# A transformer layer pair on eight cores: the opening of the program written in another order

## The chip, the cores and the metric

The kernel runs on the 8 cores of one Trainium2 chip. Every core runs the same program on two of the sixteen sequences and holds all the weights; the cores don't talk to each other. The time is device microseconds of the slowest core.

## The reference

An attention block and a feed-forward block, each between two normalisations, on x of shape (16, 1024, 256), in float32:

```python
x = x + layernorm(attention(layernorm(x)))      # 16 heads of 16, causal softmax
x = x + layernorm(ffn(layernorm(x)))            # 256 -> 1024 -> 256, relu

def ffn(x):                                     # weights of -1, 0, 1
    Wq1, Wq2 = quantize(W1), quantize(W2)       # clip(round(W / (mean|W| + 1e-5)), -1, 1)
    return relu(x @ Wq1.T + b1) @ Wq2.T + b2
```

## The kernel before

**The program.** Four segments run one after the other: `opening` (the first sequence's normalisation, queries, keys, values and the first scores' maxima), `first` and `last` (trips over the four head groups of a sequence, mixed with the dense work of the next or of the one before), and `closing`. Each is a list of items such as `("qk", 0, 1, 0)`. Every engine walks the same list and takes from it what is its own, so the order of the list is the order on each engine, and each engine is in order. `OPENING` is written out by hand; the trips are laid out by `trip` from `PLAN`, whose numbers are slots: one slot for each score product of a key tile (`st`).

**Chunks, groups, stacks.** A sequence has 1024 rows in two chunks of 512. The sixteen heads go in four groups of four; group 4 of the opening is group 0 of the first trip. Scores are made in bfloat16 from three terms of a float32 number: HI, MID and LO. `qk` makes queries (w = 0) or keys (w = 1) of a chunk on PE; ScalarE takes the high term, VectorE the rest, ScalarE the middle term from it, and VectorE the low term (`ql`). Twelve parts are then copied by DMA into `qst` and `kst` (the stacks), so that one matmul of 96 rows adds up six pairs of terms. A thirteenth DMA fills in three more rows with zeros. There are two slots of stacks, for even and odd groups. Rows 96 to 127 of both slots hold factors for the causal mask (`spread`).

**Maxima.** `s` items are score products made only for their row maxima: 11 for chunk 0, 27 for chunk 1 of a group, each reduced by VectorE (`pm`). `split` and `nm` split the maxima into three terms and transpose them; SP writes them (`nmT`) into the query stack, and only then can the `st` products of that chunk be made, whose exponentials ScalarE takes (`probs`). `pv` multiplies these by the values.

**Values.** `v` makes the values of two row tiles on PE in twelve matmuls. VectorE adds the bias on the way to `vst`, and POOL copies one head group at a time to `v` (`vcopy`). The same buffers hold raw weights before: `vst` the qkv and out weights, `y`, `hat_y` and `r` those of the feed-forward, whose sums of absolute values ScalarE takes (`gsum`) for the scale `gamma`.

**Banks.** Results of PE on the side of VectorE go around a ring of four banks in the opening and the first trip (`ring_d0` to `ring_d2` and `facc`), of three after it; the scores around three (`ring_a`). Each segment starts its ring at bank 0, and its first uses wait until everything of the segment before has been taken (`free`, `wait_a_free`). `warm` items are matmuls whose result nobody reads.

**Queues.** All DMAs but a few are issued by SP, in order. The opening's SP program is: x chunk 0, weights of q and k, x chunk 1, `load_weights` (the rest of the weights, at L831 and after), stacks of chunk 0 and 1, chunk 0's maxima (`stack_max`), stacks of group 1. POOL issues the other stack parts (`HW_STACKS` says how many are SP's).

Of the kernel before, what the change touches and what calls it, by code (L numbers as in the profile page):

```python
# [39 lines left out]
P = 128  # L40
# [34 lines left out]
HW_STACKS = 7  # L75
HW_STACKS_1 = 10
# [18 lines left out]
WARM = (75, 30, 40, 36, 2)  # L95
# [11 lines left out]
        ("scores", 0, 1): (-4, 9, 8, 13),  # L107
# [8 lines left out]
        ("qk", 1): (10, 13, 26, 28),  # L116
# [9 lines left out]
        ("vcopy", -1): (-20,),  # L126
# [188 lines left out]
def unit_steps(units):  # L315
# [14 lines left out]
    ("warm", 3), ("split", 4, 0), ("nm", 4, 0), ("gsum", 0), ("gsum", 1), ("s0", 0), ("s0", 1), ("s0", 2), ("gsum", 2),  # L330
    ("s0", 3), ("v", 3), ("s0", 4), ("vcopy", 0), ("warm", 4), ("s0", 5), ("warm", 4), ("s0", 6), ("warm", 4), ("s0", 7),
    ("vcopy", 1), ("warm", 4), ("s0", 8), ("gamma",), ("warm", 4), ("s0", 9), ("vcopy", 2), ("warm", 4), ("s0", 10),
    ("warm", 4), ("s0", 11), ("warm", 4), ("s0", 12), ("warm", 4), ("s0", 13), ("warm", 4), ("s0", 14), ("warm", 4),
    ("s0", 15), ("warm", 4), ("s0", 16),
# [23 lines left out]
def transformer_block(nc, x, w_qkv, b_qkv, w_out, b_out, w1, b1, w2, b2, out):  # L358
# [36 lines left out]
    def counted(what, item, name):  # L395
# [8 lines left out]
        if what == "d_take":  # L404
            return item[1:] if kind == "lo" else item if kind in ("v", "s", "nm", "ot", "o", "gamma") else None
# [21 lines left out]
    class Segment:  # L427
# [39 lines left out]
        def place(self, what, item, buffers):  # L467

            return self.index[what][item] % buffers
# [14 lines left out]
    with ctx:  # L484
# [339 lines left out]
        def _(sp):  # L824
# [5 lines left out]
            def load_weights():  # L830
                for part in (1, 2):  # L831
                    load_qkv(part, qkv_loaded)
# [707 lines left out]
```

## Time and profile before

| | |
|---|---|
| time, median of 3 runs | 424.49 us (423.97 to 425.68) |
| profiled execution | 424.79 us, span of its slowest core (core 1) 423.2 us |
| spans of the cores | 417.4 to 423.2 us |
| busy share, core 1 | PE 90%, VectorE (DVE) 77%, ScalarE (ACT) 63%, GpSimd (POOL) 42% |
| chain that ended last | PE 58%, VectorE 11%, SP's queue 9%, issue 7%, POOL 6% |

Spans and times in rows are microseconds from the first instruction of the core. A clock of 1.00 is 2.4 GHz for PE, 0.50 is 1.2 GHz. A timeline row gives start, duration, engine, line, operation, output and inputs, the count of the like instructions merged in it, and in brackets how long the engine was idle before it and what ended that.

### The profile page before, as it was taken

What the parts mean: (1) busy time and instruction counts of PE and PEld (TensorE: products, weight loads), DVE (VectorE), ACT (ScalarE), POOL (GpSimd) and SP (SyncE); (2) the same over time, 40 slices, a digit from 0 to 9 for tenths busy, and PEclk for the clock granted to TensorE, in tenths of its full rate; (3) what the DMA queues carried; (4) which work ended last, traced back from release to release, by engine and by line L of the source; (5) the groups of instructions that cost most, each with busy time, mean ns of one, the idle gap of its engine ahead of it and who ended that gap; (6) DMA issues with size and microseconds to landing.
All of it is one profiled execution on the core that took longest, in us unless ns stands there. A gap on an engine that the chain in (4) does not pass through costs nothing.

```text
span 423.2 us, 10933 instructions; the slowest of 8 cores (417.4 to 423.2 us)
## 1 busy us (share of the span) xinstructions
PE 381.6 (90%) x2943; PEld 231.2 (55%) x2943; DVE 327.7 (77%) x705; ACT 267.6 (63%) x586; POOL 178.9 (42%) x274
## 2 busy tenths in 40 slices
PE   6678789999999999999998989999999998797991
PEld 6566444444346455433574445656666652287891
DVE  2969886899999768798878888898877856466663
ACT  1534047766977686686658875855666758648761
POOL 5790215286885624302215634114543335514342
PEclk9989969999999999999999999999999999998997
DMA  6753270022121002202230131024201000100011
GB/s 171 213 119 84 59 184 15 0 77 79 29 58 54 21 8 83 67 1 81 78 102 0 28 87 41 3 78 121 61 3 50 2 3 2 51 2 0 3 51 50
DMA packets 27826, 23.49 MB, mean 56 GB/s; under 512 B 6474, under 2 KB 27402, under 8 KB 27770
## 3 DMA queue, kind: packets, MB, share of 16 engines
q1 hardware_dynamic: 27418, 22.34, 18.8%
q8 instruction: 28, 0.46, 0.5%
q0 software_dynamic: 352, 0.46, 0.5%
q14 instruction: 28, 0.23, 0.2%
HBM read 7.74 MB, written 2.10 MB: 23 GB/s over the span
## 4 chain that ended last, share of the span: by engine, by line
PE 58%; DVE 11%; SPq 9%; issue 7%; POOL 6%; DMA 4%; ACT 4%; DVEq 0%; ACTq 0%; POOLq 0%
PE acc L1378 11%; PE ring_a L1362 11%; PE ring_d L1399 10%; SPq L809 8%; PE ring_a L1493 5%; PE facc L1508 5%; PE ring_d L1322 4%; DVE pm L1170 3%; DMA qst<-factors 3%; PE ring_d L1455 3%; DVE stats L1292 2%; PE facc L1399 2%; POOL rstd L1018 2%; PE ring_d L1439 2%; DMA bqk_col<-L_attn_b_qkv 2%
## 5 line engine op out<-in xcount | busy, mean ns | idle before, releaser
L1077 ACT ACTIVATE probs<-ring_a 128x512 f32<-128x512 f32 (+3 forms) x384 | 168.9, 493 | 83.7 <-PE ring_a L1362 82.3
L1170 DVE TENSOR_REDUCE pm<-ring_d 128x1 f32<-128x512 f32 (+3 forms) x256 | 157.6, 653 | 19.5 <-PE ring_d L1399 18.2
L1362 PE MATMUL ring_a<-qst,kst 99*128 99x512 bf16 (+3 forms) x384 | 120.2, 332 | 3.2 <-ACT probs L1077 2.7
L1399 PE MATMUL ring_d<-kst,qst 128*128 128x128 bf16 (+4 forms) x491 | 93.5, 276 | 9.5 <-DMA qst<-factors 3.3
L1004 POOL TENSOR_SCALAR_AFFINE_SELECT probs<-probs 128x512 f32<-128x512 f32 x64 | 42.3, 662 | 96.3 <-ACT probs L1077 95.4
L1378 PE MATMUL acc<-probs,v 128*17 128x512 f32 (+3 forms) x768 | 80.4, 491 | 0.2
L1399 PEld LDWEIGHTS ring_d<-kst,qst 128*128 128x128 bf16 (+1 forms) x491 | 38.3, 99 | 54.1 <-issue 41.4
L1362 PEld LDWEIGHTS ring_a<-qst,kst 99*128 99x128 bf16 x384 | 36.0, 98 | 43.9 <-issue 33.4
L1170 DVE TENSOR_REDUCE pm<-facc 128x1 f32<-128x512 f32 (+3 forms) x48 | 31.5, 656 | 5.3 <-PE facc L1399 5.1
L1508 PE MATMUL facc<-w2T,h_hi 128*128 128x256 f32 x128 | 30.8, 322 | 3.5 <-DVE h_lo L699 3.0
L677 ACT ACTIVATE r<-ring_a,b_col 128x256 f32<-128x256 f32 x54 | 22.6, 469 | 17.4 <-PE ring_a L1493 16.9
L1015 POOL TENSOR_SCALAR var<-mv 128x2 f32<-128x2 f32 (+1 forms) x20 | 6.4, 321 | 59.5 <-DVE mv L1299 59.3
L699 DVE TENSOR_TENSOR h_lo<-r,h_hi 128x512 fp32r<-128x512 f32 x32 | 24.5, 765 | 5.8 <-ACT h_hi L691 5.6
L1508 PEld LDWEIGHTS facc<-w2T,h_hi 128*128 128x128 f32 x128 | 20.8, 192 | 9.2 <-issue 7.8
L1378 PEld LDWEIGHTS acc<-probs,v 128*17 128x17 f32 x768 | 13.0, 95 | 23.4 <-issue 21.7
L1508 PE MATMUL facc<-w2T,h_lo 128*128 128x256 f32 x128 | 25.5, 280 | 0.0
L1292 DVE BATCH_NORM_STATS2 stats<-y 128x6 f32<-128x256 f32 x48 | 17.9, 416 | 4.8 <-POOL y L712 3.3
L1399 PE MATMUL facc<-kst,qst 128*128 128x128 bf16 (+4 forms) x85 | 18.5, 289 | 1.6 <-DMA qst<-factors 1.0
L1018 POOL TENSOR_TENSOR rstd<-var,half_neg 128x2 f32<-128x2 f32 (+1 forms) x22 | 19.8, 900 | 0.0
L1508 PEld LDWEIGHTS facc<-w2T,h_lo 128*128 128x128 f32 x128 | 19.7, 190 | 0.0
L689 POOL CAST h_hi<-r 128x512 fp32r<-128x512 f32 x16 | 10.2, 639 | 21.4 <-ACT r L677 14.2
L1341 PE MATMUL ring_a<-ident_bf 128*128 128x128 bf16 x205 | 16.4, 241 | 2.3 <-POOL ident_bf L939 2.3
(174 smaller groups left out, 604.3 us busy)
## 6 DMA issues: line engine op xcount, KB each, us to landing
qst<-qc SPq DMA_DIRECT2D x93, 64.0 KB, 3.1
kst<-kc SPq DMA_DIRECT2D x92, 64.0 KB, 3.0
xin<-x SPq DMA_DIRECT2D x4, 512.0 KB, 5.1
xin<-x SPq DMA_DIRECT2D x2, 1024.0 KB, 6.3
out<-y SPq DMA_DIRECT2D x3, 512.0 KB, 3.4
y<-L_ffn_W SPq DMA_DIRECT2D x1, 1024.0 KB, 9.6
vst<-L_attn_W_qkv SPq DMA_DIRECT2D x6, 128.0 KB, 6.3
hat_y<-L_ffn_W SPq DMA_DIRECT2D x1, 512.0 KB, 10.4
```

The source lines that it names most:

```text
L677: op = nc.scalar.activation(dst, src, ACT.Relu, bias=bias)
L699: ops.tensor_tensor(h_lo[:, u % HB, :, :], r[:, u % RB, :, :], h_hi[:, u % HB, :, :].bitcast(F32), ALU.subtract).then_inc(h_lo_done, 1)
L809: eng.dma_start(dst, src[heads, term, cols]).then_inc(done, 16)
L1004: nc.gpsimd.affine_select(out=diag, in_=diag, compare_op=ALU.is_ge, fill=0.0, base=0, pattern=[[0, GROUP], [1, P]], channel_multiplier=-1) ...
L1018: nc.gpsimd.tensor_tensor(rstd[:, e, 0:t], var[:, e, 0:t], half_neg[:, 0:t], ALU.pow).then_inc(ln_sems["rstd"][k], 1)
L1077: nc.scalar.activation(probs[seg.step(g, s) % PT][:, j, off:BANK], bank[:, off:BANK], ACT.Exp, scale=SCALE).then_inc(a_taken, 1)
L1170: nc.vector.tensor_reduce(pm[:, k0 // BANK, i, js[0]:js[-1] + 1], bank[:, 0:w * len(js)].rearrange("p (j w) -> p j w", w=w), AX_X, ALU.max ...
L1292: op = nc.vector.bn_stats(stats[:, e, i, :], src[:, t0 + i, :])
L1362: nc.tensor.matmul(bank[:, off:BANK], kst[g % 2][0:ROWS, j, P * kt:P * (kt + 1)], qst[g % 2][0:ROWS, c, j, off:BANK], start=True, stop=Tru ...
L1378: mm = nc.tensor.matmul(acc[QUAD * j:QUAD * j + HD + 1, off:BANK], v[:, kt, GROUP * (g % NG) + j, 0:HD + 1], probs[seg.step(g, s) % PT][:, ...
L1399: mm = nc.tensor.matmul(bank[:, n * w + x0:n * w + x1], qst[g % 2][0:rows, i // CT, j, P * (i % CT):P * (i % CT + 1)], kst[g % 2][0:rows, ...
L1508: mm = nc.tensor.matmul(facc[:, D * t:D * (t + 1)], h[:, u % HB, i, P * t:P * (t + 1)], w2T[:, f, :], start=(f == 0 and n == 0 and t == 0) ...
```

## The change

- **Stacks by parts.** `HW_STACKS` goes. `first_stacks` issues each of the twelve parts as soon as its term exists: SP the high and low terms (8 parts), POOL the middle ones (4).
- **Loads.** w1 is loaded by SP behind chunk 0's stacks, after POOL's stacks of that chunk have landed; the first half of w2 and b1 behind chunk 1's stacks, the second half of w2 and b2 behind chunk 0's maxima. Each load has its own semaphore. Values' weights (part 2) come ahead of part 1's.
- **Order.** Chunk 0's maxima stand among the query, key and value products of chunk 1; chunk 1's statistics come later; 6 instead of 17 of chunk 1's maxima products are in the opening, the other 21 go into slots 0 to 13 of the first trip. `gsum` 2, `gamma` and three `vcopy` go there too, and `qk` 1 starts at slots 13 and 14 instead of 10 and 13.
- **Engines.** In the opening ScalarE takes the values (without bias) and POOL adds the bias in `vcopy`. VectorE spreads the factors to stack slot 0 only, and SP copies them to slot 1. ScalarE runs a one-element Exp first.
- **Rings go on.** A segment starts its ring where the one before stopped, if the sizes agree, and waits only for the last user of the bank.

```diff
-HW_STACKS = 7
-HW_STACKS_1 = 10
+SYNC_STACKS = (((2, 0), (4, 0), (5, 0), (0, 1), (3, 1), (4, 1), (0, 0), (2, 1)),) * 2
+POOL_STACKS = (((3, 0), (1, 0), (5, 1), (1, 1)),) * 2
-WARM = (75, 30, 40, 36, 2)
+WARM = (112, 24, 64, 12, 8)
-        ("scores", 0, 1): (-4, 9, 8, 13),
+        ("scores", 0, 1): (0, 13, 13, 14),
-        ("vcopy", -1): (-20,),
+        ("gsum", 2): (3,),
+        ("gsum", 3): (5,),
+        ("gamma",): (6,),
...
-            return self.index[what][item] % buffers
+            return (self.index[what][item] + self.start(what)) % buffers
...
+        def last_user(self, what, item, buffers):
+
+            n = self.index[what][item]
+            if n >= buffers:
+                return self, list(self.index[what])[n - buffers]
...
+        def first_stacks(eng, seg, c, stacks, done):
+
+            waited = set()
+            for n, w in stacks:
+                term = PAIRS[n][w]
+                if (term, w) not in waited:
+                    if term == HI:
+                        eng.wait_ge(hi_done, seg.done("hi", "qk", 0, c, w))
+                    elif term == MID:
+                        eng.wait_ge(qm_done, seg.done("ql", "ql", 0, c, w))
+                    else:
+                        eng.wait_ge(ql_done, seg.done("ql", "ql", 0, c, w))
+                    eng.nop(nofuse=True)
+                    waited.add((term, w))
+                stack_part(eng, 0, c, 2 * n + w, done)
...
-                    stack(seg, NG, 0, 0, HW_STACKS)
-                    stack(seg, NG, 1, 0, HW_STACKS_1)
+                    first_stacks(sp, seg, 0, SYNC_STACKS[0], first_stacked[0])
+
+                    sp.wait_ge(pool_stacked[0], 16 * len(POOL_STACKS[0]))
+                    sp.dma_start(y[:, :, :], w1.rearrange("(t p) d -> p t d", p=P)).then_inc(ffn_loaded[0], 16)
+                    first_stacks(sp, seg, 1, SYNC_STACKS[1], first_stacked[1])
+
+                    sp.wait_ge(factors_spread[0], 2)
+                    sp.dma_start(kst[1][ROW_MAX:P], kst[0][ROW_MAX:P]).then_inc(factors_spread[1], 16)
+                    sp.dma_start(qst[1][ROWS:P], qst[0][ROWS:P]).then_inc(factors_spread[1], 16)
+                    sp.dma_start(raw_w2[0], w2[0:P, :]).then_inc(ffn_loaded[1], 16)
+                    sp.dma_start(b1_col[:, :], b1.rearrange("(c p) -> p c", p=P), allow_slow_non_contiguous=True).then_inc(ffn_loaded[1], 16)
                     stack_max(seg, NG, 0)
+                    sp.dma_start(raw_w2[1], w2[P:2 * P, :]).then_inc(ffn_loaded[2], 16)
+                    sp.dma_start(b2_row[:, :], b2.partition_broadcast(P)).then_inc(ffn_loaded[2], 16)
...
+            act.wait_ge(const_pool, 4)
+            nc.scalar.activation(gpart[:, 0:1], neg_round[:, 0:1], ACT.Exp)
...
+                        act.wait_ge(d_full, seg.done("d", *item))
+                        nc.scalar.activation(vst[:, 2 * u:2 * u + 2, :], ring_d[seg.place("d", item, DR[seg.name])][:, :].rearrange("p (t d) -> p t d", t=2),
+                                             ACT.Copy).then_inc(v_taken, 1)
```

How the order moves, at three places. On PE, the maxima products of chunk 0 (outputs from `kst0,qst0`) before, behind the last value product, with the bank that each writes:

```order
L1322 MATMUL ring_d2<-wqkv_hi,xT_lo 128x256 x2
L1399 MATMUL facc<-kst0,qst0 128x128 x4
L1399 MATMUL ring_d0<-kst0,qst0 128x128 x4
L1399 MATMUL ring_d1<-kst0,qst0 128x128 x4
L1399 MATMUL ring_d2<-kst0,qst0 128x256
L1399 MATMUL ring_d2<-kst0,qst0 128x128
```

And now, behind the query product of chunk 1 (`xT_lo,wqkv_hi` is its last third) and around the key product; what PE waits for stands in brackets:

```order
L1529 MATMUL ring_d2<-xT_lo,wqkv_hi 128x512
L1473 MATMUL facc<-kst0,qst0 128x128 [waits d_taken,const_dve,factors_spread0,first_stacked0,pool_stacked0]
L1473 MATMUL facc<-kst0,qst0 128x128 x3
L1473 MATMUL ring_d0<-kst0,qst0 128x128 [waits d_taken]
L1473 MATMUL ring_d0<-kst0,qst0 128x128 x3
L1473 MATMUL ring_d1<-kst0,qst0 128x128 [waits d_taken]
L1473 MATMUL ring_d1<-kst0,qst0 128x128 x3
L1529 MATMUL ring_d2<-xT_hi,wqkv_hi 128x512 [waits d_taken,hi_done]
```

The first three maxima products stand ahead of the key product, and that needs the bank (`ring_d2`) of the query product again.

On ScalarE, the end of the opening before: the high and middle terms of chunk 1, the three sums of the feed-forward weights, then the first exponentials:

```order
L1101 ACTIVATE qc<-ring_d,bqk_col 128x512
L1101 ACTIVATE kc<-facc,bqk_col 128x512
L1108 ACTIVATE qc<-rest 128x512
L1108 ACTIVATE kc<-rest 128x512
L1053 ACTIVATE att,gpart<-y 128x2048
L1053 ACTIVATE att,gpart<-hat_y 128x1024
L1053 ACTIVATE att,gpart<-r 128x1024
L1077 ACTIVATE probs<-ring_a 128x512 x4
```

And now:

```order
L1173 ACTIVATE qc<-ring_d,bqk_col 128x512
L1173 ACTIVATE kc<-ring_d,bqk_col 128x512
L1180 ACTIVATE qc<-rest 128x512
L1180 ACTIVATE kc<-rest 128x512
L1125 ACTIVATE att,gpart<-y 128x2048
L1117 ACTIVATE vst<-ring_d 128x512 x3
L1125 ACTIVATE att,gpart<-hat_y 128x1024
L1117 ACTIVATE vst<-ring_d 128x512
L1149 ACTIVATE probs<-ring_a 128x512 x4
L1125 ACTIVATE att,gpart<-r 128x1024
```

The values stand between the sums, and the last sum behind the first four exponentials.

On SP, around chunk 0's maxima (`nmT`) before, from the last parts of chunk 1's stacks to the first of group 1's (`qst1`, `kst1`):

```order
L809 DMA qst0<-qc 16x4x512
L809 DMA kst0<-kc 16x4x512
L879 DMA qst0<-nmT 3x16x128
L809 DMA qst1<-qc 16x4x512
L809 DMA kst1<-kc 16x4x512
```

And now:

```order
L842 DMA kst0<-kc 16x4x512
L960 DMA kst1<-kst0 32x4096
L961 DMA qst1<-qst0 29x4096
L962 DMA hat_y<-L0_ffn_W2 128x1024
L963 DMA b1_col<-L0_ffn_b1 128x8x1
L915 DMA qst0<-nmT 3x16x128
L965 DMA r<-L0_ffn_W2 128x1024
L966 DMA b2_row<-L0_ffn_b2 128x256
L842 DMA qst1<-qc 16x4x512
```

Four DMAs stand between the stacks and the maxima, and two between the maxima and group 1's stacks.

## Rows read from the trace of the kernel before

**Rows 1.** The list of cores: span and mean granted clock.
```profile
core 1: 423.2 us, clock 0.976
core 2: 417.4 us, clock 0.979
core 3: 422.3 us, clock 0.976
```

**Rows 2.** Timeline of core 1 around the start of the first trip.
```profile
43.95 0.87 SPq L879 DMA_DIRECT2D qst<-nmT  x1
55.54 1.22 PE L1399 MATMUL ring_d<-kst,qst 96*128 96x256 bf16 x5 [1.53 <-DVE pm L1170]
63.45 0.76 SPq L801 DMA_DIRECT2D qst<-factors  x1
66.45 0.73 SPq L879 DMA_DIRECT2D qst<-nmT  x1
68.88 0.38 PE L1362 MATMUL ring_a<-qst,kst 99*128 99x512 bf16 x1
```

**Rows 3.** Timelines of PE on core 3 (first row) and core 2 (second).
```profile
67.72 0.38 PE L1362 MATMUL ring_a<-qst,kst 99*128 99x512 bf16 x1 [1.16 <-DMA qst<-nmT]
66.20 0.38 PE L1362 MATMUL ring_a<-qst,kst 99*128 99x512 bf16 x1
```

**Rows 4.** The chain on core 3: start, duration, what.
```profile
64.41 3.17 DMA qst<-nmT
```

**Rows 5.** The chain that ended last, on core 1: start, duration, what.
```profile
28.24 2.56 PE facc L1455 x6
30.80 4.55 PE ring_d L1322 x36
40.90 1.28 DVE pm L1170 x2
62.89 1.61 PE ring_d L1455 x6
```

**Rows 6.** Timeline of core 1, the opening.
```profile
8.68 1.28 ACT L773 ACT_TABLE_LOAD   x1 [8.68 <-POOL shift L1021]
9.97 2.07 ACT L773 ACTIVATE hat_x<-xin,shift,rstd 128x256 f32<-128x256 f32 x4
10.91 0.58 SPq L839 DMA_DIRECT2D hat_y<-L_ffn_W  x1
10.95 0.90 DVE L748 CAST wqkv_hi<-vst 128x128 fp32r<-128x128 f32 x4 [3.91 <-DMA bqk_col<-L_attn_b_qkv]
11.96 1.22 DVE L751 TENSOR_TENSOR wqkv_lo<-vst,wqkv_hi 128x128 fp32r<-128x128 f32 x4
14.59 6.81 SPq L841 DMA_DIRECT2D b_row<-L_ffn_b  x1
16.55 2.36 DVE L1153 COPY kst<-factors 32x4096 bf16<-32x4096 bf16 x2
18.83 3.85 DVE L1153 COPY qst<-oT 32x4096 bf16<-32x4096 bf16 x2
25.08 1.00 DVE L785 TENSOR_TENSOR kc<-rest,kc 128x512 bf16<-128x512 f32 x1
25.97 0.70 PE L1455 MATMUL ring_d<-xT_hi,wqkv_hi 128*128 128x512 f32 x2 [2.53 <-ACT xT_hi L1091]
33.07 1.90 ACT L1053 ACTIVATE att<-y 128x2048 f32<-128x2048 f32 x1
33.88 1.28 DVE L1247 TENSOR_TENSOR vst<-ring_d,bv_row 128x512 f32<-128x512 f32 x2
```

**Rows 7.** DMA issues: KB each, median us from issue to landing.
```profile
kst<-kc SPq DMA_DIRECT2D x92, 64.0 KB, 3.0
y<-L_ffn_W SPq DMA_DIRECT2D x1, 1024.0 KB, 9.6
```

**Rows 8.** Windows of core 1: length, busy of PE, PEld, DVE, ACT, POOL, granted clock, DMA share, GB/s.
```profile
28.00:31.00 3.00, 3.00 (x9) 2.39 (x8) 0.75 (x1) 0.79 (x2) 2.85 (x6) 0.50 0.89 183
```

More of the change, by code:

```diff
@@ L404, in counted @@
         if what == "d_take":
+            if kind == "v" and name == "opening":
+                return None
             return item[1:] if kind == "lo" else item if kind in ("v", "s", "nm", "ot", "o", "gamma") else None
@@ L579, in transformer_block @@
         qk_loaded = sem("qk_loaded")
+        v_loaded = sem("v_loaded")
         qkv_loaded = sem("qkv_loaded")
-        ffn_loaded = sem("ffn_loaded")
+        o_loaded = sem("o_loaded")
+        ffn_loaded = [sem(f"ffn_loaded{i}") for i in range(1 + DK)]
         const_pool = sem("const_pool")
@@ L584, in transformer_block @@
         factors_made = sem("factors_made")
-        factors_spread = sem("factors_spread")
+        factors_spread = [sem(f"factors_spread{i}") for i in range(2)]
         wqkv_split = [sem(f"wqkv_split{part}") for part in range(3)]
@@ L654, in wait_a_free @@
         def wait_a_free(eng, seg, claim):
-            n = seg.index["a_claim"][claim]
-            if n < AR:
-                need(eng, a_taken, seg.base["a_act"])
-                need(eng, a_taken_dve, seg.base["a_dve"])
-            else:
-                wait_a_taken(eng, seg, *list(seg.index["a_claim"])[n - AR])
+            last = seg.last_user("a_claim", claim, AR)
+            if last:
+                wait_a_taken(eng, last[0], *last[1])
         def relu(eng, seg, item):
@@ L1046, in work @@
                     kind, *key = item
-                    if kind == "gsum":
+                    if kind == "v" and seg.name == "opening":
+                        u, = key
+                        if u == 0:
+                            for part in range(3):
+                                act.wait_ge(wqkv_split[part], WQKV_SPLIT[part])
+                        elif u == TT // 2 - 1:
+                            act.wait_ge(wo_split, 2)
+                        act.wait_ge(d_full, seg.done("d", *item))
+                        nc.scalar.activation(vst[:, 2 * u:2 * u + 2, :], ring_d[seg.place("d", item, DR[seg.name])][:, :].rearrange("p (t d) -> p t d", t=2),
+                                             ACT.Copy).then_inc(v_taken, 1)
+                    elif kind == "gsum" and key[0] <= DK:
                         i, = key
-                        act.wait_ge(ffn_loaded, FFN_LOADS)
+                        act.wait_ge(ffn_loaded[i], FFN_LOADS[i])
                         need(act, gamma_step, i)
@@ L1234, in work @@
                         add_ql(dve, nc.vector, seg, item)
-                    elif kind == "v":
+                    elif kind == "v" and seg.name != "opening":
                         u, = key
-                        if seg.name == "opening":
-                            if u == 0:
-                                for part in range(3):
-                                    dve.wait_ge(wqkv_split[part], WQKV_SPLIT[part])
-                            elif u == TT // 2 - 1:
-                                dve.wait_ge(wo_split, 2)
-                        elif u == 0:
+                        if u == 0:
                             need(dve, v_copied, seg.ia * NG)
@@ L1314, in _, with wait_d_free @@
             pe.wait_ge(const_pool, N_CONST)
+            def wait_d_free(seg, item):
+                last = seg.last_user("d", item, DR[seg.name])
+                if last and last[0].name == "opening" and last[1][0] == "v":
+                    pe.wait_ge(v_taken, last[1][1] + 1)
+                elif last:
+                    pe.wait_ge(d_taken, last[0].done("d_take", *last[1]))
             def rows_product(bank, i, lhs_hi, lhs_lo, cols, w_hi, w_lo, f0, lo_taken):
```

95 lines of the change are left out of this document (55 added, 40 removed), and 16 rows, old and new, of the table OPENING.

## The prediction

> **What bounds the kernel now.** The page gives PE as the busiest engine, but the change touches only what happens before the first trip through the layers, so I read the list of cores first, then the chain that ended last, then the timeline of the first 70 us with its windows, and last SP's queue on three cores.
>
> The cores finish 5.8 us apart [rows 1], though they run the same program, and most of that is made early. The common mark that I use is PE's first score product of head group 0 against chunk 1 (the first of the `st` steps that needs chunk 1's maxima). It starts at 68.88 on core 1, the slowest and the one of the page, at 67.72 on core 3 and at 66.20 on core 2 [rows 2, 3]. Core 2 is 2.7 us ahead at the mark and 5.8 ahead at the end; core 3 is 1.2 ahead and 0.9 ahead at the end. So time won before the mark is carried to the end at about one for one, with a scatter of a us or more.
>
> Before the mark, the chain of core 1 runs through VectorE more than through PE: the weight split that waits for the bias columns (10.95), the rests and parts of chunk 0's queries and keys, the maxima at 0.64 us each (two in 1.28), then PE's products [rows 5, 6]. What the reader is to see is that the engines take turns: PE makes the value products while VectorE waits, then VectorE takes the maxima while PE idles or runs warm-up products. On core 1 the maxima of chunk 0 reach SP at 43.95, which I call T0. Behind T0 stands a second chain: SP issues the maxima, then 24 stack DMAs, two fills and two loads of x, and is through at 64.21; only then can it issue chunk 1's maxima. On core 1 these come later (66.45), so SP is idle for 2.2 us; on core 3 they are issued at 64.41, straight after the last fill, and PE waits 1.16 us for them [rows 2 to 4]. SP's queue is thus almost as long as VectorE's work.
>
> **The change, part by part, by a walk through the opening.** The first 10.9 us stay: the bias columns land then in both orders, and VectorE's split ends at 13.18 [rows 6]. The dummy Exp takes the table load of 1.28 us off ScalarE's path, so hat_x is made from 8.68 to 10.75 and its transposes could start about 1.3 us sooner; 37 more warm-up products before them take some of that back. But the query product waits for the split in any case, and starts at 13.4.
>
> From there the durations are those of the rows: six products of 512 columns 1.6 us at full rate, twelve of 256 columns 1.5 (36 in 4.55), a maximum 0.64, the spread of one stack's factors (2.36 + 3.85)/2 = 3.1 [rows 5, 6]; about 0.1 to 0.15 us for each hand-over, as between the timeline's rows. Chunk 0's key product ends at 16.75. With chunk 1's statistics put behind the low parts of xT, and ScalarE's norms of chunk 1 and the spread put behind the query and key parts, VectorE makes the last key part at 20.0, where it ended at 26.08. Spread of slot 0 alone to 23.1; norms of chunk 1 to 21.2, transposes, chunk 1's query product at 23.2, first maxima product at 25.2 (it stood behind the value products, which end at 35.35). Its stacks are there: SP and POOL issue a part as soon as it exists, the last at 20.6, and a stack DMA lands 3.0 us after its issue [rows 7].
>
> Then products and maxima alternate, and the ring of four banks decides. Chunk 1's key product needs the query's bank, whose rest VectorE takes after two maxima: 27.85 (28.24 before, so nearly all of the lead is spent on maxima). The first value product needs the key's bank: 31.3. ScalarE sums w1 from 31.95 to 34.05 and takes value products from 34.1 in place of VectorE's adds (two in 1.28). The third value product starts at 35.5, the last maximum ends at 38.1, the split of the maxima and their transposition add 1.8 as before (42.17 to 43.95): T0 = 39.9 if PE keeps its full rate, 4.0 earlier.
>
> It will hardly keep it. Before, PE had idled for 2.53 us when it resumed at 25.97, and in the 3 us from 28 its granted clock was 0.50, that is 1.2 GHz [rows 6, 8]; a key product took 2.56 there, for 1.6 at 2.4 GHz [rows 5]. The new order leaves gaps of 1.6 us before the key product and 0.9 before the first value product. I take one such spell, over the key product: +1.1, T0 = 41.0. Bounds: 39.9 with none; 43.9 if the spell lasts over three value products too, each 1.5 made 2.6, less what lay in waits.
>
> Behind T0: VectorE has 27 maxima of chunk 1, 17.3 us; with four short steps for gamma and 1.8 for the split and the transposition the maxima reach SP 19 to 20 us after T0. SP needs longer: 64.21 - 43.95 = 20.26, and the change puts two loads there that were issued in the opening, the second half of w2 (its first half took 0.58 to issue [rows 6]) and b2_row, 0.6 each with the gap: 21.4. The issue at T0 + 21.5 and 3.3 us to PE (64.41 to 67.72) give the mark at T0 + 24.8 = **65.8**: 3.1 earlier than on core 1, 1.9 earlier than on core 3.
>
> Nothing is counted for these. The copy of the factors to slot 1 by two DMAs: SP issues them after chunk 1's last stacks, at about 35, 5 us before T0, and group 1's maxima need them after the mark; without that cover they cost 1.2. POOL's adds of the bias in place of plain copies: one stands before the first trip, the rest before groups that start later. POOL's splits, done by about 28.6, before ScalarE's first value at 34.1. The wait for POOL's chunk 0 stacks ahead of w1: behind it on SP stand chunk 1's stacks, whose first part exists 2.5 us later. If w1 needs its 9.6 us again [rows 7], the first value is taken 1.2 later and T0 is up to 0.7 later. The rings that go on: at the first trip's start PE waited 1.53 us for a maximum [rows 2]; that lies within VectorE's chain and gives way to SP's. At the later trips I count nothing.
>
> Core 1 would end at 423.2 - 3.1 = 420.1, core 3 at 422.3 - 1.9 = 420.4. The slowest decides, and the run is 1.6 us longer than the span (424.79 against 423.2): **422.0**, against 424.79 of the profiled run and 424.49 of the median, 0.6% less.
>
> **A rule weighed.** The row shows that PE, idle for 2.5 us, fell to 1.2 GHz shortly after it had resumed [rows 6, 8]. The Trainium skill, "TensorE: Matmul & The Clock Gate", section "Part 1: The HAM clock gate", says that an idle stretch puts the array back to half rate and sustained work releases it. By that rule the new order, which mixes small maxima products and waits into the large ones, pays more than the sum counts; by the row, one spell, the sum is 422.0; by the rule, with no release until the value products are through, it is the first rival's 424.9. The trace agrees that a gap can cost a spell; how long one lasts here no run has shown yet.
>
> **Rivals.** *Half rate through the values* (no change). The gaps near 26 and 30 us keep PE at 1.2 GHz from the key product to the third value product: T0 = 43.9, the mark at 68.7, and the run at 424.6 (core 1 alone; 424.9 by core 3, whose mark would be 1 us later). For it: the spell at 28 in the run before. Against: the value products stand close together from 31.3 on, and the old ones, 36 products in 4.55, ran at nearly the full rate.
>
> *SP blocks at a moved load* (slower). Before, b2_row held SP for 6.81 us behind b1_col and the halves of w2 [rows 6]. Now it stands behind chunk 0's maxima and the second half of w2, and 28 issues and chunk 1's maxima stand behind it. Held as long, the mark moves 6.2 us, to 72.0, and the run to 428.2; it turns the gain into a loss once SP is held for over 2.8 us more. Against: far fewer bytes are in flight there. The skill, "DMA: Bandwidth & Descriptors", section "Queues, rings and completion order", has each DMA engine take the descriptors of one ring in order; by that rule the maxima's own 12 KB also stand behind the first half of w2 and b1_col's 4-byte pieces. The trace has no such pair by itself; a late landing there is covered by six maxima, 3.9 us.
>
> *More than the sum.* PE keeps its rate: T0 = 39.9, mark 64.7, run 420.9; a spread over the cores as before takes it to 419.5.
>
> **How the numbers follow.** Forecast 0.45 (421.2 to 423.0), more 0.20 (419.3 to 421.2), half rate 0.22 (423.2 to 425.5), SP blocked 0.13 (425.5 to 428.5). Leaving out the last and a thin lower end gives 419.3 to 425.6; the forecast's own range is 421.2 to 423.0. A change under 0.5% of the median, 2.1 us, can't be told from none here: faster means below 422.4. That is all of "more" and some two thirds of the forecast: 0.50; the rest of the forecast, the half-rate case and the mild end of the last are the same: 0.40; slower 0.10.
>
> **What would show it.** Right: no table load after shift; last key part of chunk 0 near 20; first maxima product near 25; T0 between 40 and 42; chunk 1's maxima issued straight behind the last fill, with PE waiting for them; the mark near 66. Wrong: T0 at 43 or later with a clock of 0.50 over the value products; a DMA issue of several us on SP after T0; VectorE, not SP, last before the mark; or a mark that is early and a lead that is gone by the middle of the run.

## The result: slower, and the profile after

The changed kernel takes **434.0 us** (median), the kernel before 424.78 in the same comparison: the ratio is 1.0205, with a 95% interval of 1.0166 to 1.0243. The median is over four executions; in one of them (463.25 us) the cores 4 to 7 show a lower clock, and the ratio is over the other three, whose median is 433.6. The prediction was 422.0 us. The profiled execution took 434.39 us, 9.6 more than that of before.

The list of cores of the changed kernel answers to [rows 1]; all eight are late by about as much.

```profile
core 1: 432.5 us, clock 0.964
core 2: 430.9 us, clock 0.972
core 3: 430.8 us, clock 0.965
```

The opening of core 1 in the timeline (start, duration, engine, line, operation, and in brackets the idle time ahead and what ended it) answers to [rows 6]:

```profile
6.50 1.41 DVE L1357 BATCH_NORM_STATS2 stats<-xin 128x6 f32<-128x256 f32 x4 [4.42 <-DMA xin<-x]
10.37 2.07 ACT L806 ACTIVATE hat_x<-xin,shift,rstd 128x256 f32<-128x256 f32 x4 [7.32 <-POOL shift L1070]
21.94 0.69 DVE L818 TENSOR_TENSOR kc<-rest,kc 128x512 bf16<-128x512 f32 x1 [0.23 <-ACT kc L1180]
22.67 1.22 DVE L1224 COPY kst<-factors 32x4096 bf16<-32x4096 bf16 x1
27.46 0.40 PE L1473 MATMUL facc<-kst,qst 128*128 128x128 bf16 x4
34.15 1.90 ACT L1125 ACTIVATE att<-y 128x2048 f32<-128x2048 f32 x1
41.85 0.22 DVE L1268 COPY nmT<-facc 48x128 bf16<-48x128 bf16 x1 [0.54 <-PE facc L1481]
```

No table load stands behind the shift, the last key part comes at 22.6 where it came at 26.08, the first product for the maxima at 27.5, and T0 (SyncE issues chunk 0's maxima) is 42.15 where it was 43.95. Up to here the order of the prediction's walk holds, with the last key part 2.6 us and the first maxima product 2.3 us later than it has them. On this core x0 (chunk 0 of x) landed 1.7 us later than before, which is most of that. Then the same timeline shows this:

```profile
36.42 0.59 SPq L960 DMA_DIRECT2D kst<-kst  x1
37.05 0.75 SPq L961 DMA_DIRECT2D qst<-qst  x1
37.86 0.52 SPq L962 DMA_DIRECT2D hat_y<-L_ffn_W  x1
38.42 0.71 SPq L963 DMA_DIRECT2D b_col<-L_ffn_b  x1
42.15 5.70 SPq L915 DMA_DIRECT2D qst<-nmT  x1
47.90 0.49 SPq L965 DMA_DIRECT2D r<-L_ffn_W  x1
54.11 1.06 ACT L1125 ACTIVATE att<-hat_y 128x1024 f32<-128x1024 f32 x1 [14.07 <-DMA b_col<-L_ffn_b]
55.16 0.58 ACT L1117 ACTIVATE vst<-ring_d 128x512 f32<-128x512 f32 x1
55.89 0.58 PE L1473 MATMUL ring_d<-kst,qst 96*128 96x512 bf16 x1 [13.44 <-ACT vst L1117]
56.58 0.69 DVE L1241 TENSOR_REDUCE pm<-ring_d 128x1 f32<-128x512 f32 x1 [12.95 <-PE ring_d L1473]
75.73 0.75 SPq L915 DMA_DIRECT2D qst<-nmT  x1
78.10 0.38 PE L1435 MATMUL ring_a<-qst,kst 99*128 99x512 bf16 x1
```

ScalarE stands for 14.07 us at its second sum (`gsum` 1, over the first half of w2, tile `hat_y`). Its semaphore also counts b1_col. Behind it in ScalarE's order is the last value tile, behind that TensorE's third product of chunk 1's maxima, which needs its bank, and behind that VectorE: three engines idle together from 44 to 54 us. SyncE at the same time is held for 5.70 us at the maxima, for 0.87 before [rows 2]. On the eight cores these are 9.9 to 14.2 us for ScalarE and 2.2 to 5.8 for SyncE. The mark comes at 78.10, 9.2 us later than in [rows 2], and the run is 9.6 later: here nearly the whole loss is made.

In the chain that ended last on core 1 the whole gap is one piece (start, duration, what; first row). The list of landings (KB each, us from issue to landing) has w1 land faster than in [rows 7] (6.4 us for 9.6), and b1_col as late as the chain:

```profile
38.42 15.25 DMA b_col<-L_ffn_b
```
```profile
y<-L_ffn_W SPq DMA_DIRECT2D x1, 1024.0 KB, 6.4
b_col<-L_ffn_b SPq DMA_DIRECT2D x1, 4.0 KB, 15.3
```

The windows of core 1 (length, busy of PE, PEld, DVE, ACT, POOL, granted clock, DMA share, GB/s) show that it isn't a matter of bandwidth:

```profile
36.00:38.00 2.00, 2.00 (x18) 1.82 (x18) 1.22 (x3) 1.10 (x4) 1.76 (x2) 1.00 1.24 195
42.00:44.00 2.00, 0.45 (x2) 0.04 (x1) 1.35 (x3) 0.00 (x0) 0.00 (x0) 0.86 0.08 25
44.00:46.00 2.00, 0.00 (x0) 0.00 (x0) 0.00 (x0) 0.00 (x0) 0.00 (x0) 0.50 0.06 25
46.00:48.00 2.00, 0.00 (x0) 0.00 (x0) 0.00 (x0) 0.00 (x0) 0.00 (x0) 0.50 0.07 29
48.00:50.00 2.00, 0.00 (x0) 0.00 (x0) 0.00 (x0) 0.00 (x0) 0.00 (x0) 0.50 0.53 139
```

From 42 to 48 us the mean busy share of the 16 DMA engines is 0.06 to 0.08, about one engine of sixteen. The clock falls to 0.50 (1.2 GHz) while TensorE idles; before, it stood there from 28 to 31 us [rows 8].

Two marks help to read all runs: T0, and SyncE's issue of chunk 1's maxima of the same group. Both are taken on every core of each profiled execution. The means over eight cores, with the range of T0, and the span of the slowest core (us):

| kernel | T0 | T0 to chunk 1's maxima | these to the end | mean span | slowest |
|---|---|---|---|---|---|
| before | 43.8 (42.7 to 44.5) | 21.3 | 355.7 | 420.8 | 423.2 |
| after | 41.7 (39.8 to 43.7) | 32.1 | 357.1 | 430.9 | 432.5 |

The change wins 2.1 us up to T0, loses 10.8 between the two maxima and 1.4 behind them. The experiments go after the second and then the third figure.

### The profile page after: what moved, and what is told of

Same layout as the page of the kernel before. It is cut to its first block, busy times and chain, and to the rows that moved or that the text cites. A ratio compares the mean times of both kernels' runs of the same rounds, so it can differ in the third digit from the quotient of the medians.

```text
span 432.5 us, 10995 instructions; the slowest of 8 cores (429.3 to 432.5 us)
## 1 busy us (share of the span) xinstructions
PE 379.8 (88%) x2966; PEld 231.7 (54%) x2966; DVE 322.9 (75%) x699; ACT 269.7 (62%) x591; POOL 179.8 (42%) x275
## 4 chain that ended last, share of the span: by engine, by line
PE 65%; DVE 9%; DMA 6%; issue 6%; ACT 4%; SPq 4%; POOL 4%; ACTq 0%; DVEq 0%; POOLq 0%
PE acc L1451 13%; PE ring_a L1435 12%; PE ring_d L1473 12%; PE ring_a L1567 6%; PE facc L1582 5%; DMA b_col<-L_ffn_b 4%; PE ring_d L1529 3%; SPq L842 3%; PE ring_d L1395 3%; PE facc L1473 2%; PE ring_d L1513 2%; DVE pm L1241 2%; DVE stats L1357 2%; DMA qst<-factors 2%; POOL rstd L1067 1%
## 5 line engine op out<-in xcount | busy, mean ns | idle before, releaser
L1473 PE MATMUL ring_d<-kst,qst 96*128 96x512 bf16 (+4 forms) x484 | 93.4, 279 | 20.9 <-ACT vst L1117 13.4
L1053 POOL TENSOR_SCALAR_AFFINE_SELECT probs<-probs 128x512 f32<-128x512 f32 x64 | 42.2, 662 | 97.9 <-ACT probs L1149 97.3
L1473 PEld LDWEIGHTS ring_d<-kst,qst 96*128 96x128 bf16 (+1 forms) x484 | 38.0, 98 | 65.7 <-issue 53.4
L1582 PEld LDWEIGHTS facc<-w2T,h_hi 128*128 128x128 f32 x128 | 20.6, 190 | 9.0 <-issue 7.6
```

The lines of the kernel that those rows point to most:

```text
L1053: nc.gpsimd.affine_select(out=diag, in_=diag, compare_op=ALU.is_ge, fill=0.0, base=0, pattern=[[0, GROUP], [1, P]], channel_multiplier=-1) ...
L1473: mm = nc.tensor.matmul(bank[:, n * w + x0:n * w + x1], qst[g % 2][0:rows, i // CT, j, P * (i % CT):P * (i % CT + 1)], kst[g % 2][0:rows, ...
L1582: mm = nc.tensor.matmul(facc[:, D * t:D * (t + 1)], h[:, u % HB, i, P * t:P * (t + 1)], w2T[:, f, :], start=(f == 0 and n == 0 and t == 0) ...
```

## The experiments

**First theories.** A: ScalarE's wait for b1_col, 1024 pieces of 4 bytes, is the loss, since the chain and the wait both name it. B: SyncE's block at the maxima is. C, the rival to both: neither, but the order itself or the half clock behind the gap. Four kernels.

`e1_wait_moved` (b1_col is counted by the semaphore of the third sum):
```
-  ..., FFN_LOADS = ..., (16, 16 * 2, 16 * 2)
+  ..., FFN_LOADS = ..., (16, 16, 16 * 3)
-  sp.dma_start(b1_col[:, :], ...).then_inc(ffn_loaded[1], 16)
+  sp.dma_start(b1_col[:, :], ...).then_inc(ffn_loaded[2], 16)
```


> The changed kernel with one wait moved: the load of b1_col is issued at the same place, ahead of the maxima, but ScalarE waits for it at its third sum (the second half of w2) and no longer at its second. Theory A (the 9.5 us are ScalarE's wait of 14.07 us at the second sum, with v 3 and TensorE's scores behind it): the wait is gone, the mark comes 8 to 10 us earlier, 423 to 426 us. Theory B (the loss is SyncE, held 5.70 us at the transfer of the maxima behind the 1024 pieces): that block stays, and the maxima land 4.8 us later than with the 0.87 us of before, so the kernel keeps half of the loss, 427 to 430 us. Theory C (the order of the opening itself, or the half clock after it): no change, 432 to 435 us.

Measured: 1.0208 of before (1.0183 to 1.0233). The gain that A expects is missing, and so is B's half of it. ScalarE still stands at the same sum on core 1, for 11.37 us, now put down to `hat_y` itself, which has that semaphore for itself here and lands 13.9 us after its issue: 512 KB in whole rows are as late as the small pieces.

```profile
hat_y<-L_ffn_W SPq DMA_DIRECT2D x1, 512.0 KB, 13.9
```

`e2_whole_rows`:
```
-  sp.dma_start(b1_col[:, :], b1.rearrange("(c p) -> p c", p=P), ...)...
+  sp.dma_start(b1_col[:, :], b1.rearrange("(p c) -> p c", p=P))...
```


> The changed kernel with one load in another shape: b1_col is filled by 128 pieces of 32 bytes, a partition's eight values side by side, where it was 1024 pieces of 4 bytes; the place, the bytes and the waits stay. (The values of b1 then stand in another order, so that part of the computation is changed.) Theories A and B alike: the landing falls from 15.3 us to 3 to 6 us, the wait at the second sum to under 4 us, SyncE's block at the maxima to under 1.5 us, and the time to 420.5 to 424 us. Theory C: 432 to 435 us although the wait is gone. If the landing stays over 10 us, it is not the number of pieces that makes it long, and the time stays at 432 to 435 us.

Measured: 1.0292 (1.0253 to 1.0330). SyncE is no longer blocked at the maxima (0.83 us), so B falls too, but ScalarE waits 15.89 us on core 1 for 128 pieces. The number of pieces doesn't make the landing long.

`e3_scalar_queue` (the load of b1_col behind ScalarE's dummy Exp, on its queue; waited for at the third sum):


> The changed kernel with the load of b1_col issued by ScalarE, on its own queue, as its second instruction (after the dummy Exp, near 3 us) and waited for at the third sum. Theories A and B: neither the wait nor the block on SyncE's queue is left, 420.5 to 424 us; if the pieces slow the first tile of x, which lands in these microseconds, up to 1.5 us more. Theory C: 432 to 435 us.

Measured: 1.0268 (1.0250 to 1.0287). b1_col isn't on SyncE's queue at all. The timeline of core 1 in this run:

```profile
37.12 0.74 SPq L961 DMA_DIRECT2D qst<-qst  x1
37.91 0.53 SPq L962 DMA_DIRECT2D hat_y<-L_ffn_W  x1
54.70 1.06 ACT L1125 ACTIVATE att<-hat_y 128x1024 f32<-128x1024 f32 x1 [14.54 <-DMA hat_y<-L_ffn_W]
```

`hat_y` needs 16.7 us. Whoever is waited for, the data come at 50 to 56 us in these four kernels. That e2 and e3 are slower still than the changed kernel is not explained: their SyncE, not held, issues the second half of w2 sooner (43.15 in e3 for 47.90), but no run tests whether that matters.

`e4_before_b1_moved` (before, with b1_col issued just ahead of `stack_max(seg, NG, 0)` and waited for at the second sum):


> The kernel before with only the load of b1_col moved, from behind the weights (13.28 us) to just ahead of the transfer of the first maxima, with a semaphore of its own that the second sum waits for, as in the changed kernel. Theory A: issued near 40.2 us it lands near 55 us, ScalarE stands at the second sum until then with v 3 behind it, and the kernel is 6 to 10 us slower than before, 431 to 435 us. Theory B: only the block of the maxima, 4 to 5 us, 428 to 430 us. Theory C: no change, 424 to 426 us; it may even gain, since b2_row no longer blocks SyncE for 6.81 us in the opening.

Measured: 1.0002 (0.9984 to 1.0020). On core 1 b1_col is issued at 38.93 and ScalarE goes on at 41.38, 2.45 us later:

```profile
38.93 0.57 SPq L915 DMA_DIRECT2D b_col<-L_ffn_b  x1
41.38 1.06 ACT L1056 ACTIVATE att<-hat_y 128x1024 f32<-128x1024 f32 x1 [7.70 <-DMA b_col<-L_ffn_b]
```

The same small pieces at the same time are quick where one thing is not ahead of them. A and B are out; I had named the releaser that the profile shows last, and not what it had waited behind.

**Theory D.** What stands ahead of `hat_y` on SyncE in the four slow kernels and neither in before nor in e4 is L961, the copy of the query factors to slot 1: 29 partitions (99 to 127) of 8 KB. The list of DMA packets of the changed kernel on core 1 from 43 to 48 us:

```profile
DMA packets 17, 0.14 MB, mean 28 GB/s; under 512 B 0, under 2 KB 0, under 8 KB 0
q1 hardware_dynamic: 17, 0.14, 6.6%
```

17 packets of 8 KB in 5 us, 0.29 us each, with 6.6% of sixteen engines, or 1.06 engines: they go one after another on a single one. At that rate 29 of them are 8.5 us, an estimate. The copy of the key factors ahead of it has 32 partitions, and in its window (36 to 38 above, with other transfers in flight) the share is 1.24. The Trainium skill, "DMA: Bandwidth & Descriptors", section "Why a DMA increments its semaphore by 16 and not by 1", says that a DMA uses the largest number of engines up to 16 that divides the outermost size on both sides, and gives 127 partitions as a case of one engine; by that rule 29 partitions run on one and 32 on sixteen. The trace agrees, with 1.06 engines for the 29. By the same rule the 128 partitions of `hat_y` have a share on every engine, the busy one too.

`f1_rows_split` (the two waits for the copies go from 32 to 80 with it):
```
-  sp.dma_start(qst[1][ROWS:P], qst[0][ROWS:P]).then_inc(factors_spread[1], 16)
+  for first, end in ((P - 16, P), (P - 24, P - 16), (P - 28, P - 24), (P - 29, P - 28)):
+      sp.dma_start(qst[1][first:end], qst[0][first:end]).then_inc(factors_spread[1], 16)
```


> The changed kernel with the copy of the query factors to slot 1 (29 partitions of 8 KB) issued as four transfers of 16, 8, 4 and 1 partitions; nothing else. Theory D, formed after the first four runs: the 29 pieces run on one DMA engine, one after another, and everything issued behind them has a share on that engine (the first half of w2, b1_col, the maxima). Then the first half of w2 and b1_col land in under 6 us, ScalarE's wait at the second sum falls from 14 us to under 4, TensorE's gap from 13.4 us to under 3, SyncE's block at the maxima to under 1.5 us, the mark comes near 66 to 69 us, and the time is 421 to 425 us. Theory C (the order itself or the half clock): 432 to 435 us. Theory A in what is left of it (b1_col is slow by itself, 11 us as before): the wait stays at 8 us or more, 428 to 432 us.

Measured: 1.0039 (1.0021 to 1.0057). 1.7 of the 2.05% are gone with this one edit; C is refuted for the bulk. Core 1 of this run:

```profile
38.25 0.56 SPq L963 DMA_DIRECT2D hat_y<-L_ffn_W  x1
42.49 0.84 SPq L915 DMA_DIRECT2D qst<-nmT  x1
45.46 1.06 ACT L1126 ACTIVATE att<-hat_y 128x1024 f32<-128x1024 f32 x1 [5.08 <-DMA b_col<-L_ffn_b]
```

ScalarE's wait is 2.0 to 6.7 us over the cores, more than D's "under 4", and the median of 427.6 us is above D's 421 to 425: the loads are now issued behind four copies.

`f2_loads_first` (the first half of w2 and b1_col ahead of the two copies; the copy stays):


> The changed kernel with the first half of w2 and b1_col issued ahead of the two copies of the factors; the copy of 29 partitions stays one transfer. Theory D: the second sum no longer waits (the two land in under 6 us), v 3 and the maxima of chunk 1 go on, but the maxima of chunk 0, the second half of w2, b2_row and the stacks of group 1 still stand behind the one busy DMA engine until near 48 us. If ScalarE's wait is what costs, most of the loss is gone, 423 to 427 us; if the maxima and stacks cost as much, 428 to 432 us. Theory C: 432 to 435 us.

Measured: 1.0192 (1.0162 to 1.0223), from two executions of 433.5 and 434.5 us, above the 428 to 432 that D allows. ScalarE's wait is under 2 us on all cores, and the loss is nearly whole. Core 5, the slowest:

```profile
45.46 0.81 SPq L915 DMA_DIRECT2D qst<-nmT  x1
57.42 0.59 PE L1435 MATMUL ring_a<-qst,kst 99*128 99x512 bf16 x1 [8.86 <-DMA qst<-nmT]
```

The maxima take 12 us from issue to TensorE, for 3.2 before [rows 4]. So the copy has two victims, the sum and the maxima, and the second alone keeps nearly all of the loss in the time. On the mean of the cores it is less: 28.0 us from T0 to chunk 1's maxima, for 32.1 with both and 21.3 before. No run leaves the first alone.

`f3_before_copies` (before, with VectorE's spread for slot 0 only and the two copies ahead of `stack_max(seg, NG, 0)`):


> The kernel before with one part of the change alone: VectorE spreads the factors into slot 0 only (3.1 us less of its work in the opening), and SyncE copies them to slot 1 by the same two transfers, just ahead of the first maxima. w2 and b1_col are loaded early there, so no sum waits. Theory D: the maxima and group 1's stacks stand behind the 29 pieces for about 9 us; the mark moves by 3 to 6 us and the time is 427 to 431 us, slower, although VectorE has less to do. Without D the time is 421.5 to 425 us.

Measured: 1.0038 (1.0019 to 1.0058), the low end of what D expects: VectorE has less to do and T0 is 1.0 us earlier, but from T0 to chunk 1's maxima the mean goes from 21.3 to 23.9. D's 3 to 6 us at the mark are missed: SyncE issues chunk 1's maxima 1.6 us later on the mean. With the loads out of its way, as here, the same copy costs 2.6 us of that stretch, for the 10.8 of the change.

`f4_split_and_loads` (f1, with the second half of w2 and b2_row ahead of the maxima):


> As f1_rows_split, and the second half of w2 and b2_row are issued ahead of the maxima of chunk 0, where SyncE is idle, so that two issues less (1.15 us) stand between these and the maxima of chunk 1. Theory D with SyncE's queue as the chain behind T0: up to 1.2 us faster than f1_rows_split, 420 to 424 us. If VectorE's chain is the longer one: the same as f1_rows_split within 0.5 us. Theory C: 432 to 435 us.

Measured: 1.0071 (1.0044 to 1.0099), no gain: SyncE's two issues are not what is left.

**What is left.** With the copy mended the kernel should be at 422, and f1 is some 4 us above (1.0039 of 424.8 is 426.4). Theory E: ScalarE's rest of a wait. F: x0's landing, 4.6 to 7.6 us after the start, another core each time.

`g1_loads_first_32` (the copy with 32 partitions, as that of the key factors, and both copies behind the loads of w2's first half and b1_col, here written in short):
```
+  ... loads of raw_w2[0] and b1_col ...
   sp.dma_start(kst[1][ROW_MAX:P], kst[0][ROW_MAX:P])...
-  sp.dma_start(qst[1][ROWS:P], qst[0][ROWS:P])...
-  ... loads of raw_w2[0] and b1_col ...
+  sp.dma_start(qst[1][ROW_MAX:P], qst[0][ROW_MAX:P])...
+  sp.wait_ge(factors_spread[1], 32)
   stack_max(seg, NG, 0)
```


> The changed kernel with the first half of w2 and b1_col issued ahead of the copies of the factors, and the copy of the query factors as one transfer of 32 partitions (the three rows of maxima with it, which the maxima and the fill overwrite later), waited for ahead of the maxima of chunk 0. Theory D: no one-engine transfer is left, and the two loads have 4 us until the second sum. Theory E (what is left of the loss in the run with four transfers is ScalarE's wait of 2.0 to 6.7 us at the second sum): that wait falls under 2 us on all cores, the maxima of chunk 1 follow those of chunk 0 by 21 to 22.5 us on the slowest cores (23.5 to 26.2 there), and the time is 422 to 424.5 us. Theory F (what is left is x0: it lands 4.6 to 7.6 us after the start, another core each time, and the new order hands that on to the maxima, so that the slowest core decides): 425 to 427.5 us, with the slowest core the one whose x0 lands last.

Measured: 1.0001 (0.9983 to 1.0020): the whole loss against before is gone. ScalarE waits 0 to 2.8 us, and the stretch behind T0 is 20.6 on the mean, both nearly as E has it, but E's 422 to 424.5 us are missed (425.6), which leaves the kernel in F's 425 to 427.5; yet the slowest core (3) isn't the one with the last x0, as F would have it. One likely cause is this kernel's own wait, which holds the maxima; core 3:

```profile
40.80 0.22 DVE L1269 COPY nmT<-facc 48x128 bf16<-48x128 bf16 x1 [0.54 <-PE facc L1482]
45.32 0.88 SPq L915 DMA_DIRECT2D qst<-nmT  x1
```

`g2_all_loads_first` (g1, with the second half of w2 and b2_row ahead of that wait):


> As g1_loads_first_32, and the second half of w2 and b2_row are issued ahead of the maxima of chunk 0 too. If SyncE's queue is the chain behind T0, as the prediction had it, 0.6 to 1.2 us faster than g1_loads_first_32; if VectorE's maxima are, the same within 0.5 us.

Measured: 1.0001 (0.9981 to 1.0021), the same; T0 is 0.9 later and the stretch behind it 1.0 shorter.

`g4_before_x_late` and `g5_x_late` (before, and g1, with `load_x(seg, (0,))` and `load_x(seg, (1,))` exchanged):


> The kernel before with the loads of the two chunks of x exchanged: chunk 0 comes about 1.5 to 2 us later on every core. Theory F says of the order of before that it hides a late chunk 0 (cores with 4.6 and with 6.95 us to its landing reached T0 within 0.5 us of each other): T0 moves by less than 0.7 us and the time by less than 0.7 us, 425 to 426.5. If it doesn't hide it: 1.5 to 2 us slower.

> As g1_loads_first_32 with the two chunks of x exchanged in the same way. Theory F: the new order starts its whole chain with chunk 0, so T0 moves by nearly all of the 1.5 to 2 us, and the time by 1 to 2.5 us against g1_loads_first_32. Without F: the same as g1_loads_first_32 within 0.5 us.

Measured: 1.0076 (1.0054 to 1.0098) and 1.0166 (1.0140 to 1.0191). The exchange delays x0 by 4.7 us on the mean in before and by 4.4 in g1, not by 2, so F's numbers can't be held against it. T0 moves by 3.7 in before (43.8 to 47.5) and by 5.8 in the new order (43.3 to 49.1), there by more than x0 itself, so the exchange moves something else too. The new order is the more sensitive, but before doesn't hide a late x0 either. F stays half open.

`h1_copies_early` (g1, with the two copies right behind chunk 0's stacks, ahead of w1, so that its wait is met long before):


> As g1_loads_first_32, with the two copies of 32 partitions issued where SyncE idles, after chunk 0's stacks and ahead of w1 (near 25.5 us), so that they have landed long before the maxima of chunk 0; the first half of w2 and b1_col stay behind chunk 1's stacks. Theory G: what the prediction missed beside the one-engine copy is nothing of the order itself; g1_loads_first_32 waited 2 to 4.5 us with the maxima in hand for its copies. Then T0 is 40 to 42 us, SyncE issues the maxima within 0.4 us of VectorE's last copy, the mark comes 2 to 3 us earlier, and the time is 421.5 to 424 us, as forecast. Theory F (x0's landing handed on): T0 is 2 us later on the cores whose x0 lands after 6 us, the slowest core is one of them, and the time is 424 to 426 us. If the lead is lost later in the run whatever T0 is: 425 to 426 us with T0 early on all cores.

`h2_loads_behind_w1` (h1, with w2's first half and b1_col behind w1):


> As h1_copies_early, and the first half of w2 and b1_col are issued right behind w1, ahead of chunk 1's stacks. ScalarE's wait of 1.4 to 2.8 us at the second sum goes to 0; if it still held the third value product and with it the maxima behind it, 0.5 to 1.5 us faster than h1_copies_early. If the three quarter MB more in flight delay w1 (6.4 us to land) or chunk 1's stacks, 0.5 to 2 us slower.

`h3_all_behind_w1` (h2, with w2's second half and b2_row there too):


> As h2_loads_behind_w1, with the second half of w2 and b2_row behind w1 too: two issues less, 1.0 us, between the maxima of chunk 0 and those of chunk 1 on SyncE. If SyncE's queue ends last before the mark, as the prediction had it, 0.5 to 1.0 us faster than h2_loads_behind_w1; if VectorE's maxima do, no change; if the bytes in flight hold chunk 1's stacks up, slower.

Measured: 1.0007 (0.9982 to 1.0032), 1.0000 (0.9984 to 1.0017) and 1.0006 (0.9983 to 1.0029): all the same as before. Here SyncE issues chunk 0's maxima 0.1 us after VectorE's copy of them ends, and ScalarE waits under 1.9 us in h1 and not at all in h2. Chunk 1's maxima are issued up to 1.9 us after VectorE's copy in h1 and up to 3.3 in h2, so that SyncE's queue ends last on most cores, as the prediction has it; in h3, with two issues less, SyncE follows VectorE by 0.1 us on all cores, but the stretch behind T0 is 21.7 on the mean, no shorter. T0 still varies, in h1 from 40.5 to 46.3. The windows of core 2 (T0 40.46) and of core 4 (T0 46.26) of h1:

```profile
26.00:42.00 16.00, 11.33 (x86) 9.09 (x84) 11.31 (x23) 7.27 (x12) 7.11 (x13) 1.00 0.66 159
```
```profile
26.00:42.00 16.00, 11.08 (x64) 9.41 (x65) 8.34 (x14) 5.49 (x8) 7.09 (x14) 0.74 0.81 171
```

Core 4 makes 64 products at a mean clock of 0.74 where core 2 makes 86 at the full rate. The three cores at 1.00 reach T0 at 40.5, 41.1 and 41.6, the five others (0.74 to 0.89) at 42.8 to 46.3. This is the half-rate rival of the prediction, as theory H.

`k1_warm_gaps`, and with the same edit on h2 and h3 `k2_loads_and_warm` and `k3_all_and_warm`:
```
-  WARM = (112, 24, 64, 12, 8)          ... ("s", 2), ("qk", 0, 1, 1), ...            ("gsum", 0), ("v", 0)
+  WARM = (112, 24, 64, 12, 8, 30, 14)  ... ("s", 2), ("warm", 5), ("qk", 0, 1, 1), ... ("gsum", 0), ("warm", 6), ("v", 0)
```


> As h1_copies_early, with 30 warm-up products ahead of chunk 1's key product and 14 ahead of the first value product, where TensorE idled 1.84 and 1.04 us; they fill gaps and take no data. Theory H (the half-rate rival of the prediction): in h1_copies_early three of eight cores kept the full rate from 26 to 42 us and reached T0 at 40.5, 41.1 and 41.6; the five with a mean clock of 0.74 to 0.89 reached it at 42.8 to 46.3, and the slowest of them decides the time. With the gaps filled, the clock is 1.00 in that stretch on nearly all cores, T0 is 40 to 42 on all of them, and the time is 421.5 to 424 us. If the clock falls as often as before, or T0 is early on all cores and the time stays at 425 to 426: the lead is lost later, and H is not what keeps the gain away.

> As k1_warm_gaps, with the first half of w2 and b1_col right behind w1, so that ScalarE has no wait at the second sum. By theory H 421 to 424 us, within 0.7 us of k1_warm_gaps; if TensorE's gap behind that sum starts a later half-rate spell, this kernel is 0.5 to 1.5 us faster than k1_warm_gaps.

> As k2_loads_and_warm, with the second half of w2 and b2_row behind w1 too, so that SyncE issues nothing but chunk 1's stacks between the two maxima. By theory H 420.5 to 423.5 us; 0.5 to 1.0 us faster than k2_loads_and_warm if SyncE's queue now ends last before the mark, the same if VectorE's maxima do.

Measured: 1.0047 (1.0023 to 1.0072), 1.0038 (1.0013 to 1.0064), 1.0070 (1.0044 to 1.0097). The filled gaps do what they are for; core 2 of k2:

```profile
26.00:42.00 16.00, 14.08 (x130) 11.76 (x128) 11.64 (x24) 7.16 (x11) 7.07 (x11) 1.00 0.65 170
42.00:58.00 16.00, 12.81 (x68) 5.97 (x67) 14.34 (x33) 8.20 (x18) 1.92 (x3) 0.89 0.59 165
```

From 26 to 42 us the clock is 0.99 or 1.00 on all cores but one in each of k1 and k3, and on all in k2, where T0 is 39.1 to 43.1, 2.4 us earlier than before on the mean and 1.2 earlier than in h2. The time doesn't follow. H holds for T0 and falls for the time. The same means as above show where it goes:

| kernel | T0 | T0 to chunk 1's maxima | these to the end | mean span | slowest |
|---|---|---|---|---|---|
| f3 (before with copies) | 42.8 | 23.9 | 356.1 | 422.8 | 427.2 |
| f1 | 42.5 | 24.4 | 357.3 | 424.2 | 427.6 |
| g1 | 43.3 | 20.6 | 357.3 | 421.2 | 422.5 |
| h1 | 42.7 | 20.8 | 357.0 | 420.5 | 423.4 |
| h2 | 42.6 | 21.0 | 357.4 | 421.0 | 424.4 |
| k2 | 41.4 | 21.5 | 358.7 | 421.6 | 424.6 |

The last part of the run is 355.7 to 356.1 us in the four kernels with the old order, 356.8 to 357.6 in the thirteen with the new one, and 358.7 to 359.0 in the three with filled gaps, whatever came ahead. That is the third figure of the result, and it doesn't follow the copy. What makes it isn't settled, and it isn't one place: between VectorE's copies of the maxima h1 is 0.9 us shorter than before in one stretch (35.4 for 36.3), and 1.0 longer behind the last copy (77.8 for 76.8). No run here undoes the rings that go on, the sums and gamma moved into the first trip, or POOL's added biases one by one. The granted clock is a hint only: from 66 to 126 us it is 1.00 on all cores before, 0.96 to 0.98 on all of the changed kernel, 1.00 on seven cores of h1 and 0.97 on the eighth, and 0.94 to 0.99 on seven cores of k2. But the seven of h1 at 1.00 still need 356.8 us on the mean behind chunk 1's maxima, 1.1 more than before, so this clock can't be the whole of it.

## Why the prediction was wrong

**The walk to T0: right in kind.** No table load, the earlier parts, products between the maxima: T0 was put at 41.0 and is 41.7 on the mean of the cores, 39.8 to 43.7, for bounds of 39.9 and 43.9. That one spell at half rate on every core comes so near is in part luck: from 26 to 42 us four cores keep a clock of 1.00, two of them with T0 at 39.8 and 40.1 and two at 42.2, and the others have 0.79 to 0.89 and 41.2 to 43.7. That x0 lands 4.6 to 6.5 us after the start, differently on each core, is in no term.

**The step that failed** is "Nothing is counted for these. The copy of the factors to slot 1 by two DMAs: SP issues them after chunk 1's last stacks, at about 35, 5 us before T0 [...] without that cover they cost 1.2." It counted what the copies cost SyncE to issue, not how long they run or who stands behind them. One of them, of 29 partitions, runs for about 8.5 us on one engine, and the first half of w2, b1_col and the maxima land behind it. Its price is the 10.8 us between the two maxima; with the copy made early and of 32 partitions, that stretch is 20.8 (h1), near the 21.5 of the sum.

**The queue behind T0.** "SP blocks at a moved load" had the sign right and the place wrong: SyncE is held at the maxima themselves, for 2.2 to 5.8 us, and the block is the lesser half; in e2, e3 and f2, without it (0.81 to 0.83 us), late landings cost nearly as much or more. The prediction even noted that the maxima stand behind the first half of w2 and b1_col; it took 3.9 us of maxima to cover that, without asking what stands ahead of both. ScalarE's second sum, with the last value tile and TensorE's bank behind it, was not in the text; only the sum over w1 was.

**"Time won before the mark is carried to the end at about one for one"** failed as well, by less: 1.1 to 1.9 us of a lead are lost behind chunk 1's maxima in every kernel with the new order, and 3.0 to 3.3 in those with filled gaps. The row it came from, cores that differ within one kernel [rows 1 to 3], can't tell that two kernels have different rests; and of its two cases one, core 2 with 2.7 us at the mark and 5.8 at the end, isn't one for one.

**Half rate through the values**: the mechanism is there, on five of eight cores of h1, with a T0 of 42.8 to 46.3 where the rival said 43.9. In the changed kernel it lies under the larger loss.

For the mended kernel the sum would now read, on the means of h1 against before: T0 -1.1, between the maxima -0.5, behind them +1.3, together -0.3, and the slowest core stands 2.9 above the mean where it stood 2.4. That is no change, as measured. No version here beats the kernel before by more than its interval; h1, h2, h3, g1 and g2 equal it. So of the forecast gain of 2.8 us nothing is left even without the copy: the lead at T0 is smaller than the sum's, and the rest takes it back, for a reason that stays open.

## What to carry to other kernels

A DMA that is moved costs its run on the engines and everything behind it on them, not its issue: look at its outermost size first, since 29 partitions ran for about 8.5 us on one engine, and with 32, behind the loads or early, the loss was gone (g1, h1). When a wait names a late transfer, look at what was issued ahead of it before mending the transfer: three kernels here (e1 to e3) mended what was named and none got faster. And a lead in an opening is to be followed to the end between kernels, with the remainder as a term of its own.

## What the runs showed of the hardware

A transfer of 232 KB with 29 rows kept about one DMA engine busy (1.06) and delayed a 512 KB load behind it to 13.9 and 16.7 us (e1, e3); in g1, where the load goes first, ScalarE starts on it 5.2 to 6.9 us after its issue. 1024 pieces of 4 bytes, which looked guilty, were there 2.45 us after their issue with nothing of that kind ahead (e4). TensorE's clock differs between cores that run the same program at the same time, 0.74 to 1.00 from 26 to 42 us in h1; 44 warm-up products kept it at 0.99 or 1.00 there on nearly all cores (k1 to k3), and the run did not get shorter.
